# Stacked keys on two 64-row sides, quadrant products for the maxima, a third key buffer and a reordered step in a decoder layer

### Which function is being tuned?

```python
x = x + attn(layernorm(x), wq, wk, wv, wo)            # 'bshd,bstd->bsht': heads against heads of one token
Q = (layernorm(x) @ Wq + bq);  K, V = split(ctx @ Wkv + bkv)   # ctx: (32, 1500, 128)
a = softmax(where(mask, -inf, Q K^T * scale));  x = x + (a V) @ Wo + bo
probs = softmax(z @ router.T);  top_w, top_i = top_k(probs, 2)  # z = layernorm(x)
x = x + sum_e combine[:, e] * ((silu(z @ w_gate[e]) * (z @ w_up[e])) @ w_down[e])
```

### Which lines change?

A key row's place on the partitions becomes 8 x (dimension) + lane: the two heads of a pair lie on sides of 64 rows, with lanes 0 to 5 for the part-pairs, lane 6 for the mask and lane 7 for the shift. `Qs` is filled straight by DMA with zeros between the sides, so `Qcat` and its masking go. A maximum's product now contracts over 62 rows of one side and writes 56 rows of output at partition 0 or 64: 48 products a step, two to a bank, with 24 reductions as before. Keys have three buffers, loaded in six DMAs a step instead of eighteen (the mask is a seventh instead of three). A step gets a thirteenth slot at its front, in which values, the shift rows, context transposes and the first keys come ahead of the first scores. The first half of the head products goes from VectorE to GpSimd, and two PSUM copies go from VectorE to ScalarE. CHAIN spreads over eight steps. The routing of the first 12 token tiles is done at once at step 27, and the lists are waited for one by one.

```diff
-SR = CMB * PR
-MASK_ROW = SR
-SHIFT_ROW = SR + 1
-ROWS = SR + 3
+SIDE = 64
+LANES = 8
+MASK_LANE = CMB
+MAX_ROWS = SIDE - 2
+SHIFT_ROW = 126
+KB = 3
+MT = H // 2
+MP = SIDE + S
...
-ROUTES = [(0, 4), (4, 4), (8, 4), (12, 3), (15, 1)]
+NORMS = [(0, 4), (4, 4), (8, 4), (12, 3), (15, 1)]
+ROUTES = [(0, 12), (12, 3), (15, 1)]
...
 BASE = [
-    "C Z V0 V1 V2 T0 E m m B m m m",
-    "T1 m O",
-    "T2 m K0",
-    "m m m K1 m",
-    "m K2 m S0",
-    "m S1 m m",
-    "A P0 m m",
-    "S2 m m m",
-    "m m",
-    "P1 m",
-    "M R",
-    "P2"]
+    "C E V0 V1 M R V2 T0 O T1 T2 A + K0 B",
+    "m m K1",
+    "m m K2 S0",
+    "m m P0",
+    "m m S1",
     "m m",
-    "P1 m",
-    "M R",
-    "P2"]
+    "m m m S2",
+    "m m P1",
+    "m m m",
+    "m m",
+    "m m",
+    "m m",
+    ""]
...
-        Kst = sb("Kst", [ROWS, 2, NJ, SW], BF16)
+        Kst = sb("Kst", [128, KB, NJ, SW], BF16)
-        Qs = sb("Qs", [ROWS, 2, NJ, 2, S], BF16)
+        Qs = sb("Qs", [128, 2, NJ, 2, CW], BF16)
...
+                    for c in lanes:
+                        sp.dma_start(Kst[c:128:LANES, n % KB], kpart[:, K_PART[c]]).then_inc(kst_in[n % KB], 16)
...
-            for j in range(TILES):
+            def load_list(j):
                 row = sp.value_load(table[0:1, 0, j:j + 1], min_val=0, max_val=(E + 1) * REGION - SLOT)
                 sp.dma_start(listed[:, j], scr_slot[bass.ds(row, SLOT)].rearrange("(p h) c -> p h c", h=2)
-                             ).then_inc(list_in, 16)
+                             ).then_inc(list_in[j], 16)
...
+            for j in range(XB):
+                load_list(j)
+                if j < WB:
+                    load_expert(j)
...
-                elif kind == "w1":
+                elif kind in ("w0", "w1"):
...
-                    multiply_heads(nc.gpsimd, t, 1).then_inc(mul_ready, 1)
+                    multiply_heads(nc.gpsimd, t, int(kind[1:])).then_inc(mul_ready, 1)
...
             def gather(j):
+                pool.wait_ge(list_in[j], 16)
...
-                    last = nc.tensor.matmul(bk[0:PC, 0:GK].rearrange("q (k p) -> q k p", p=KP),
-                                            Qs[0:MASK_ROW + 1, n % 2, j].rearrange("r i q -> r (i q)"),
-                                            Kst[0:MASK_ROW + 1, n % 2, j, g * GW:(g + 1) * GW].rearrange(
-                                                "r (k p) -> r k p", p=KW)[:, :, 0:KP], start=True, stop=True)
+                    side = slice(u % 2 * SIDE, u % 2 * SIDE + MAX_ROWS)
+                    for a in range(2):
+                        j = u // 2 * 2 + a
+                        last = nc.tensor.matmul(bk[a * SIDE:a * SIDE + S, 0:GK].rearrange("q (k p) -> q k p", p=KP),
+                                                Qs[side, c % 2, j, u % 2, at:at + S],
+                                                Kst[side, n % KB, j, g * GW:(g + 1) * GW].rearrange(
+                                                    "r (k p) -> r k p", p=KW)[:, :, 0:KP], start=True, stop=True)
...
-                    v.tensor_reduce(mthird[:, j, g:g + 1], bk[0:PC, 0:GK], AX.X, ALU.max).then_inc(max_taken, 1)
...
+                    v.tensor_reduce(mthird[:, u, g:g + 1], bk[0:MP, 0:GK], AX.X, ALU.max).then_inc(max_taken, 1)
```

More of the change, by code:

```diff
@@ L48 @@
 WB, YB, XB = 3, 4, 4
-ROUTES = [(0, 4), (4, 4), (8, 4), (12, 3), (15, 1)]
+NORMS = [(0, 4), (4, 4), (8, 4), (12, 3), (15, 1)]
+ROUTES = [(0, 12), (12, 3), (15, 1)]
+RT_MAX = 12
+NORM_END = (3, 4, 5)
+AT = 8
 CHUNKS = [(0, 1), (1, 1)] + [(t, 2) for t in range(2, NT, 2)]
@@ L78 @@
 RINGED = ("T", "K", "V", "m", "M", "O", "A", "gX", "gq", "gY", "gW", "gN", "gQ", "Y", "RT", "RL", "RM")
-PER_STEP = set("CZVTKSPEBOARMWm")
-MAXIMA = [(g, j) for g in range(G) for j in range(NJ)]
+PER_STEP = set("CVTKSPEBOARMWm")
+MAXIMA = [(g, u) for g in range(G) for u in range(MT)]
 BASE = [
-    "C Z V0 V1 V2 T0 E m m B m m m",
-    "T1 m O",
-    "T2 m K0",
-    "m m m K1 m",
-    "m K2 m S0",
-    "m S1 m m",
-    "A P0 m m",
-    "S2 m m m",
-    "m m",
-    "P1 m",
-    "M R",
-    "P2"]
-CHAIN = {
[6 rows of a table removed]
+    "C E V0 V1 M R V2 T0 O T1 T2 A + K0 B",
[3 more added lines that the diff above has]
+    "m m S1",
+    "m m",
+    "m m m S2",
[5 more added lines that the diff above has]
+    ""]
+LEAD = 0
+CHAIN = {
[6 rows of a table added]
+CHAIN_3 = {
+    -6: {2: "a0", 3: "a1 pa", 4: "a2", 5: "a3", 6: "a4", 7: "a5", 8: "gX", 9: "gq_0", 10: "w0_0", 11: "w1_0"}}
 FIRST = {
[3 rows of a table removed]
[3 rows of a table added]
     -1: "C V0 T0 K0 V1 V2 T1 T2 K1 K2 q0.0 q1.0 pq.0 s1.1_0 q2.0 q3.0 gY.0 s2.1_0 S0 gW.0 l0.0 pl.0 s3.1_0 l1.0 gN.0 x.1_0 gQ.0 sp0.0 sp1.0 "
[2 rows of a table removed]
[2 rows of a table added]
 EXTRA = {
[10 rows of a table removed]
-    B: {KT - 1: "Y4 Yp4 Yn4 RN4 RT4 RL4 RX4 RA4 RB4 RC4 RM4 RS4_0"}}
[11 rows of a table added]
+    B: {KT: "Y4 Yp4 Yn4 RN4 RT4 RL4 RQ2 RX2 RA2 RB2 RC2 RM2 RS2_0"}}
 def wanted(kind, w):
@@ L159, in plan @@
 def plan(w):
-    texts = [(FIRST[w], None)] if w in FIRST else [
-        (text + " " + EXTRA.get(w, {}).get(k, ""), k) for k, text in enumerate(BASE)]
+    texts = [(FIRST[w], None)] if w in FIRST else [(text, k) for k, text in enumerate(BASE)]
     left, slots = list(MAXIMA), []
@@ L166, in plan @@
         items = []
-        for name in text.split():
+        added = list(EXTRA.get(w, {}).get(k, "").split()) if k is not None else []
+        chained = []
+        if k is not None:
+            for c in range(3, len(CHUNKS)):
+                rel = w - 2 * CHUNKS[c][0]
+                table = CHAIN_3 if c == 3 and rel <= -6 else CHAIN
+                chained += [named(name, c) for name in table.get(rel, {}).get(k, "").split()]
+        before, plus, behind = text.partition("+")
+        for name in before.split() + added + chained + behind.split():
+            if not isinstance(name, str):
+                items.append(name)
+                continue
             if name == "m":
@@ L178, in plan @@
                 items.append(named(name, None))
[L179 to L184, removed]
         slots.append(items)
@@ L276, in decoder_kernel @@
             sem("ctxT_ready"), sem("k_ready"), sem("parts_ready"), sem("v_ready"))
-        kst_in = [[sem(f"kst_in{u}{g}") for g in range(G)] for u in range(2)]
-        q_ready, max_ready, shift_ready, shift_in = (
-            sem("q_ready"), sem("max_ready"), sem("shift_ready"), sem("shift_in"))
+        kst_in = [sem(f"kst_in{u}") for u in range(KB)]
+        max_ready, shift_ready, shift_in = sem("max_ready"), sem("shift_ready"), sem("shift_in")
         scores_ready, probs_ready, pv_done, o_copied = (
@@ L286, in decoder_kernel @@
         zn_ready, znT_ready, rT_mm, rT_ready = sem("zn_ready"), sem("znT_ready"), sem("rT_mm"), sem("rT_ready")
-        logit_sub, logit_exp, pick_ready, slot_ready = (
-            sem("logit_sub"), sem("logit_exp"), sem("pick_ready"), sem("slot_ready"))
+        logit_ready, logit_sub, logit_exp, pick_ready, slot_ready = (
+            sem("logit_ready"), sem("logit_sub"), sem("logit_exp"), sem("pick_ready"), sem("slot_ready"))
         counters_set, slots_in, table_ready = sem("counters_set"), sem("slots_in"), sem("table_ready")
         ew_in = [sem(f"ew_in{k}") for k in range(WB)]
-        empty_set, slots_clear, norm_out, list_in = sem("empty_set"), sem("slots_clear"), sem("norm_out"), sem("list_in")
+        empty_set, slots_clear, norm_out = sem("empty_set"), sem("slots_clear"), sem("norm_out")
+        list_in = [sem(f"list_in{j}") for j in range(TILES)]
         xs_in = [sem(f"xs_in{k}") for k in range(XB)]
@@ L344, in decoder_kernel @@
         znT = sb("znT", [D, TC])
[L345 to L353, removed]
+        logits = sb("logits", [P, NT, E])
+        lg = sb("lg", [P, RT_MAX, E])
+        lt = [sb(f"lt{k}", [P, RT_MAX, E]) for k in range(3)]
+        picked = [sb(f"picked{k}", [P, RT_MAX, E]) for k in range(2)]
+        both = sb("both", [P, E * RT_MAX])
+        upto = sb("upto", [P, E * RT_MAX])
+        before = sb("before", [P, E * RT_MAX])
+        segment = sb("segment", [P, 2, E * RT_MAX])
+        place = sb("place", [P, E * RT_MAX])
+        rr = sb("rr", [P, 6, RT_MAX])
         base = sb("base", [128, E])
         count = sb("count", [128, E])
-        slot_f = sb("slot_f", [P, 2, TPC])
+        slot_f = sb("slot_f", [P, 2, RT_MAX])
         slot = sb("slot", [P, 2, NT], I32T)
@@ L395, in decoder_kernel @@
         probs = sb("probs", [KP, 2, 2, 4 * PC])
-        Qs = sb("Qs", [ROWS, 2, NJ, 2, S], BF16)
-        mthird = sb("mthird", [PC, NJ, G])
-        mrow = sb("mrow", [PC, NJ])
-        shift = sb("shift", [NJ, 2, PC], BF16)
+        Qs = sb("Qs", [128, 2, NJ, 2, CW], BF16)
+        mthird = sb("mthird", [MP, MT, G])
+        mrow = sb("mrow", [S, H])
+        shift = sb("shift", [H, 2, S], BF16)
         osb = sb("osb", [128, 4, 64])
@@ L449, in start_copies @@
                 sp.wait_ge(ones_made, 1)
```

(121 more changed lines are left out.)

158 lines of the change are left out of this document (66 added, 92 removed), and 43 rows, old and new, of tables (CHAIN, EXTRA, FIRST).

### What did one profiled run look like?

How to read it: one execution, slowest core, us unless ns; L and a number is a source line. 1 busy time by engine, 2 the same in 40 slices (tenths; PEclk the granted TensorE clock), 3 DMA queues, 4 the chain that set the end, 5 groups by cost and what they waited for, 6 DMA issues and landing times.

```text
span 1418.3 us, 31200 instructions
## 1 busy us (share of the span) xinstructions
PE 1102.2 (78%) x12383; PEld 713.5 (50%) x12383; DVE 954.5 (67%) x1984; ACT 639.4 (45%) x945; POOL 601.4 (42%) x529
## 2 busy tenths in 40 slices
PE   2366788888978879889788787898888998059883
PEld 1233455555555445555554454555455655047773
DVE  6788777967776888677768886778666673212212
ACT  4213445644654445446544454456454664023331
POOL 4444433633543447335434464345333421036551
PEclk8557888988998888889988898899897997579996
DMA  4664447775666656756665547476675750044453
GB/s 113 83 86 59 79 82 103 111 105 90 100 98 97 93 97 88 101 91 99 99 99 91 97 76 108 84 103 103 97 112 83 113 69 7 4 116 144 134 133 91
DMA packets 162834, 132.59 MB, mean 93 GB/s; under 512 B 55938, under 2 KB 157378, under 8 KB 162690
## 3 DMA queue, kind: packets, MB, share of 16 engines
q1 hardware_dynamic: 157554, 125.56, 53.6%
q0 software_dynamic: 3712, 4.66, 1.6%
q10 hardware_dynamic: 1424, 0.37, 0.1%
HBM read 47.03 MB, written 5.96 MB: 37 GB/s over the span
## 4 chain that ended last, share of the span: by engine, by line
PE 45%; DVE 27%; DMA 9%; issue 6%; SPq 4%; ACT 4%; POOL 3%; ACTq 0%; POOLq 0%; DVEq 0%
DVE mthird L1367 10%; PE PS L813 9%; PE PS L830 9%; PE PS L883 8%; PE PS L862 5%; PE PS L869 4%; DMA scr_ctx<-cx 3%; DMA xs<-scr_norm,listed 3%; PE PS L1006 2%; DMA Qs<-shift 2%; ACT probs L685 2%; PE PS L853 2%; PE PS L1017 2%; POOL scr_pair L648 1%; SPq L481 1%
## 5 line engine op out<-in xcount | busy, mean ns | idle before, releaser
L1367 DVE TENSOR_REDUCE mthird<-PS 112x1 f32<-112x500 f32 x768 | 483.7, 673 | 207.0 <-PE PS L883 203.5
L685 ACT ACTIVATE probs<-PS 125x896 f32<-125x896 f32 x384 | 344.4, 918 | 182.6 <-PE PS L813 182.4
L883 PE MATMUL PS<-Kst,Qs 97*112 97x500 bf16 x768 | 287.5, 437 | 54.7 <-DVE mthird L1367 17.8
L830 PE MATMUL PS<-probs,V 125*17 125x112 f32 x6144 | 249.7, 287 | 25.7 <-ACT probs L685 24.3
L813 PE MATMUL PS<-Qs,Kst 99*128 99x112 bf16 x3072 | 238.0, 229 | 25.7 <-DMA Qs<-shift 25.7
L813 PEld LDWEIGHTS PS<-Qs,Kst 99*128 99x128 bf16 x3072 | 178.8, 106 | 103.0 <-issue 63.0
L830 PEld LDWEIGHTS PS<-probs,V 125*17 125x17 f32 x6144 | 139.5, 104 | 173.0 <-issue 101.1
L587 POOL TENSOR_TENSOR kpart<-K,kpart 128x512 bf16<-128x512 f32 x96 | 113.0, 1177 | 192.4 <-ACT kpart L710 192.2
L883 PEld LDWEIGHTS PS<-Kst,Qs 97*112 97x112 bf16 x768 | 96.8, 143 | 136.3 <-DVE mthird L1367 59.9
L1459 DVE TENSOR_TENSOR hT<-sg,PS 112x512 f32<-112x512 f32 x42 | 28.9, 688 | 143.4 <-PE PS L1006 143.4
L862 PE MATMUL PS<-ctxT,Wk 128*128 128x512 f32 x192 | 107.7, 645 | 14.2 <-DVE mthird L1367 10.0
(11 more groups left out here) (208 smaller groups left out, 1184.9 us busy)
## 6 DMA issues: line engine op xcount, KB each, us to landing
Kst<-kpart SPq DMA_DIRECT2D x576, 128.0 KB
cbuf<-ctx SPq DMA_DIRECT2D x32, 750.0 KB
wg<-w_gate SPq DMA_DIRECT2D x21, 224.0 KB, 2.6
wu<-w_up SPq DMA_DIRECT2D x21, 224.0 KB, 2.9
wd<-w_down SPq DMA_DIRECT2D x21, 224.0 KB, 3.7
Qcat<-qpart SPq DMA_DIRECT2D x42, 56.0 KB, 2.3
back<-scr_pair SPq DMA_DIRECT2D x8, 224.0 KB, 3.7
Kst<-scr_mask SPq DMA_DIRECT2D x96, 8.0 KB
```

Source lines behind the costliest of these rows:

```text
L685: nc.scalar.activation(probs[:, kt % 2], PS[0:KP, 2 * (kt % 2):2 * (kt % 2) + 2, 0:4 * PC], ACT.Exp, scale=SCALE).then_inc(probs_ready, 1)
L830: last = nc.tensor.matmul(PS[32 * c:32 * c + VC, 4, r * PC:(r + 1) * PC], V[:, b % 2, kt, j, :], pr[:, j * PC:(j + 1) * PC], start=(kt == ...
L883: last = nc.tensor.matmul(bk[0:PC, 0:GK].rearrange("q (k p) -> q k p", p=KP), Qs[0:MASK_ROW + 1, n % 2, j].rearrange("r i q -> r (i q)"), ...
L1367: v.tensor_reduce(mthird[:, j, g:g + 1], bk[0:PC, 0:GK], AX.X, ALU.max).then_inc(max_taken, 1)
```

### What were the times without the change?

| | |
|---|---|
| median of 3 runs | 1416.91 us (1411.2 to 1417.25) |
| the profiled execution | 1420.15 us, span 1418.3 us |
| busy over the span | TensorE 1102.2, VectorE 954.5, ScalarE 639.4, GpSimd 601.4 us |
| busy in 150 to 1180 us (attention steps, 1030 us) | TensorE 877.1, VectorE 782.8, ScalarE 539.2, GpSimd 439.4 us |
| TensorE's granted clock in that stretch | 0.89 |
| 1180 to 1230 us (last routing) | TensorE busy 23.6 of 50 us |
| 1230 to 1418 us (experts) | TensorE busy 126.5 of 188 us |

### What was predicted before the run?

TensorE and VectorE, leaning on each other in the attention steps, were taken as the bound: 95 us less there (shift wait's 25.7 included) plus 21 from the lists takes 1417 to about 1300 us, range 1235 to 1390.

### What happened to the run time?

The edit hardly moved the run time (+0.49%).

The changed kernel takes 1422.7 us (median of 15 runs, 1417.82 to 1430.22) beside 1416.91 us before; the ratio is 1.0049, with a 95% interval of 1.0027 to 1.0070. The forecast of 1300 us was wrong: nothing was gained. The profiled execution takes 1420.1 us, its span is 1418.3 us, by chance that of before.

A forecast was written before the change was run, and what follows sets the result against it.

The forecast's parts named there:

- the relief of TensorE: Attention steps, between 150 and 1180 us: TensorE's busy time was to fall from 877 to some 733 us.
- The wait now lies behind context, key and value work: Before the score products: TensorE's 25.7 us wait for the shift rows was to be hidden behind other work.
- The products fall from 287 to about 144 us, and TensorE from 877 to 733: Maximum products in the attention steps: four quadrant products overlap, so 287.5 us fall to about 144; with only two, they stay.
- the stretch of the forecast: Attention steps between 150 and 1180 us, 1030 us long before: forecast to take about 935 us, 95 less.
- the slack of before: Attention steps: 1030 us of stretch over 877 us of TensorE busy time; the forecast allowed a little more than this.
- VectorE falls to some 715 us and then paces the rest: Attention steps: VectorE falls from 783 us, losing query masking (26.6), first head product (23.6) and two copies, then paces after the opening.
- A little more slack, because the opening has no exponentials: Opening of a step: no exponentials and few reductions there, so slack slightly above 1030 over 877; stretch about 935 us.
- One list suffices, about 21 us: Lists: the first landed 23.5 us late because all 21 were issued first; waiting for one saves about 21 us.
- Larger constant copies cost some 5 us: Start of the kernel: larger constant copies may cost some 5 us, which the forecast range holds.
- The strongest way to the other side: Quadrant products do not overlap: 287.5 us double to 575, time about 1500 us; chance of a slower kernel 0.10.

### Why was the prediction wrong?

**The main cause.** The change was forecast to bring 117 us, 95 in the attention steps and 21 behind them. It brought 17.5 us behind the steps and lost 16.7 within them. What ate the steps' gain is the landing of the shift rows, the two small copies that carry the maxima into the first scores of a step. TensorE's wait for them was forecast to vanish and grew from 25.7 to 44.2 us. When the changed kernel's scores no longer waited for them (the subtraction left out, all its work still done), it took 1373.4 us instead of 1422.7, 49 us less. In the profiled executions the steps then took 1043 us instead of 1090, and 43 of these 46 us came out of the openings, the stretches between the last exponential of a step and the first of the next. The kernel of before had a wait of 25.7 us as well, so this does not make the changed kernel 49 us worse than the old one; it is why it is not better. It is also not the whole miss: without the wait the steps are 30 us shorter than before (1073 us), not 95. With that goes the second term that failed: the relief of TensorE, which the forecast put at 144 us in the steps, was 20 there and 9 over the whole kernel. That it makes up the rest of the miss is argued below and not shown.

**"The wait now lies behind context, key and value work": the step that failed.** The forecast looked at what TensorE does while the rows travel, about 4 us of work from their issue to the first scores, and not at what is ahead of them in SyncE's queue. In quiet steps the 4 us do suffice (openings of 8.1 us with the wait or without). After most steps that copy queries they do not. Keys that were ready at 919.1 us stood behind twelve query copies, which took 7.69 us to issue; half of the keys, the mask and the next context, about 2 MB, then went out right ahead of the rows, and the two copies of 1.8 KB had landed only after 10.24 us. In front of step 1, where TensorE waited longest (9.2 us), the rows themselves stood 4.7 us behind the issuing of query copies. With the two copies issued from ScalarE's queue the wait fell from 44.2 to 18.3 us and the time to 1399.3 us. The row of before had the clue: the wait was a DMA's, and the change put larger copies and more issues into the same queue.

**"The products fall from 287 to about 144 us, and TensorE from 877 to 733": mis-sized, and not on the path.** Four products do overlap. The row from which this was read, the weighing's, does not show it: the whole-array scores' records overlap as much there (3072 of 229 ns make 238.0 us busy), so that part was right by luck. Where nothing waits, the products of two reductions took 0.34 us instead of 0.52. But the scores in front of them, which use the whole array, now hold TensorE about 0.09 us longer, so a slot went from 1.44 to 1.34 us and the products' busy time to 216 us. Values and keys took 27 us more than before, and TensorE's busy time in the stretch of the forecast went to 857 us. By the slack of before (1030 over 877), 857 us would give a stretch of some 1006, an estimate: 24 us less and not 95, near the 30 that were measured without the wait. That TensorE's work is what those steps follow is not shown, though. When the products contracted over both sides again, they took 51 us more and the time stayed (1421.7 us for 1422.7); TensorE as a whole was busy 26 us longer, at a granted clock of 0.93 instead of 0.90. So with the wait in place what the products did save was worth nothing. Two reductions of 671 ns fill 1.34 us, and TensorE waited 65 us for banks to be emptied by reductions.

The Trainium skill, in "TensorEngine Tiling (Array Packing)", section "Key Properties", says that a change of tiling mode drains TensorE. The 0.09 us more between whole-array scores and products on quarters of the array agree with it: in the kernel before the scores and the products were both of the whole array, and the scores took 0.41 us instead of 0.49. With the step's old order put back, the same scores took 0.40 us ahead of whole-array transposes and 0.50 ahead of products; and with the contraction over the whole height, so that the products used halves, they took 0.49.

**"VectorE falls to some 715 us and then paces the rest": only in part.** It fell further, from 783 to 697 us between 150 and 1180 us, and the steps did not get shorter. With half of every reduction's columns left out, 194 us of reductions went and the time fell by 39 us; the wait for the shift rows rose from 44 to 72 us in that run. VectorE bounds stretches of a step, not the step. The forecast divided one engine's busy time by an assumed slack; the steps are a chain that goes from engine to engine, and time that is freed on one is waited out at the next link.

**"A little more slack, because the opening has no exponentials": small.** The openings grew by 105 us and the bodies shrank by 89, which looks like the whole answer. It is mostly the same work in another place: without the shift wait, moving the first scores to the front took 180 us out of the openings, put 159 into the bodies (the stretches from a step's first exponential to its last), and gained 27 us, 17 of them in the steps. The other way, the old order with all else changed took 1552.1 us; TensorE then waited for key copies that had not landed (56.5 us) and before the transpose of the maxima (49.5 us).

**"One list suffices, about 21 us": right.** After the routing's last copy landed, the kernel took 178.9 us to its end instead of 196.0, 17.1 less. The first gather began 3.5 us after that copy instead of 25.9; part of the gain went into a new wait of TensorE for expert weights (10.4 us). **"Larger constant copies cost some 5 us": nearly nothing**, 0.9 us up to the first exponential of step 0.

**The strongest way to the other side**, products that do not overlap and 1500 us, did not come about.

**What stays open.** Without the shift wait the steps are some 30 us shorter than before (1043 for 1073 us between the first exponentials of steps 0 and 31). The old kernel was not run without its own wait of 25.7 us, so how much of these 30 us the other parts bring is not known. What bounds the steps at 1373 us was not shown: longer products and shorter reductions were run only with the wait in place. Why the granted clock rose with the longer products was not followed. The head products on GpSimd, the longer CHAIN and the third key buffer were not taken back one by one.

### What carries over to other kernels?

Before a wait is called hidden, list what stands ahead of the awaited copy in its queue at that moment; the issue order of one engine decides when a 2 KB copy lands, and a second queue or an earlier issue may be worth more than work to hide it behind. Price a cheaper instruction by what waits for it: make it longer once, and read the granted clock and the engine's whole busy time beside the result. If the time stays, the saving is worth nothing as long as the other waits stand. Check a saving in the busy time of the whole engine, and not of its group alone: 71 us off the products were 9 us off TensorE. In a step that goes from engine to engine, the sum of busy times predicts little; the link that closes the step (here reduction, transpose, copy, first score) has to be followed by itself.

### What did the runs show of the hardware?

Two copies of 1.8 KB had landed 10.24 us after the first was issued, right behind about 2 MB from the same issuing engine, and 7.01 us after with the same copies ahead but another engine's queue; TensorE's waits for such rows fell from 44.2 to 18.3 us in all. Products on 64-row quarters of the array ran four at once: two of 500 columns took 0.33 us and four 0.34, against 0.55 us when the contraction took the whole height. Eight whole-array scores held TensorE 0.40 us ahead of other whole-array work and 0.49 to 0.50 ahead of products on quarters or halves, which took back half of what the quarters saved. With 51 us more of products, TensorE's granted clock in the steps was 0.93 instead of 0.90, and its other work took some 25 us less.
